# Row maxima of attention scores on TensorE: one 48-row product for each head, two banks at a time

**Trace summary.** One profiled execution on the slowest core, in us unless ns is written; L12 is line 12 of the kernel. 1 busy time (PEld: TensorE's weight loads), 2 busy tenths in 40 slices (PEclk: granted clock), 3 DMA queues, 4 the chain that ended last, 5 costly groups with the idle time before them and its releaser, 6 DMA issues.

```text
span 269.6 us, 4787 instructions
## 1 busy us (share of the span) xinstructions
PE 256.9 (95%) x1770; PEld 204.6 (76%) x1770; DVE 163.0 (60%) x337; ACT 171.5 (64%) x288; POOL 121.3 (45%) x131
## 2 busy tenths in 40 slices
PE   7888989989999999999999999989999999999994
PEld 2457756857877778767788888878888887989884
DVE  3379985965768666775482665654644663654653
ACT  8369588988995999999998383177333452232220
POOL 4274573996869739698569156433030000000000
PEclk9999999999999999999999999999999999999999
DMA  7892000000002006100207700000000009800002
GB/s 212 332 409 84 1 2 0 4 6 0 2 0 78 5 0 227 50 5 0 80 2 214 216 0 4 0 0 4 0 0 0 2 29 249 233 0 0 2 1 78
DMA packets 11575, 17.07 MB, mean 63 GB/s; under 512 B 1617, under 2 KB 7953, under 8 KB 11553
## 3 DMA queue, kind: packets, MB, share of 16 engines
q1 hardware_dynamic: 11552, 16.77, 19.3%
HBM read 15.62 MB, written 1.08 MB: 62 GB/s over the span
## 4 chain that ended last, share of the span: by engine, by line
PE 74%; ACT 8%; issue 6%; DVE 5%; DMA 4%; POOL 2%; DVEq 0%; ACTq 0%; POOLq 0%
PE bank L783 25%; PE bank L894 12%; PE bank L796 11%; PE bank L837 4%; PE bank L947 4%; PE bank L790 3%; PE bank L904 3%; PE bank L861 3%; PE bank L823 2%; PE bank L816 2%; PE bank L841 2%; DMA q_t<-negm_t 2%; DMA comb_b<-comb_dram 2%; ACT prob L525 1%; ACT q_t L511 1%
## 5 line engine op out<-in xcount | busy, mean ns | idle before, releaser
L409 POOL TENSOR_TENSOR prob_lo<-prob,prob_hi 128x1536 f16<-128x1536 f32 x16 | 50.3, 3150 | 8.6 <-ACT prob_hi L532 8.6
L783 PE MATMUL bank<-x_hi,w_hi 128*128 128x512 f32 x112 | 45.6, 407 | 0.5 <-DVE h_c L751 0.4
L783 PE MATMUL bank<-x_hi,w_lo 128*128 128x512 f32 x112 | 44.2, 395 | 0.0
L783 PE MATMUL bank<-x_lo,w_hi 128*128 128x512 f32 x112 | 44.1, 393 | 0.0
L765 DVE TENSOR_TENSOR h_lo<-h_c,h_hi 128x512 fp32r<-128x512 f32 x28 | 20.3, 732 | 27.2 <-ACT h_hi L575 27.1
L609 DVE TENSOR_REDUCE negm<-bank 128x2 f32<-128x512 f32 (+1 forms) x48 | 31.5, 685 | 5.0 <-PE bank L818 3.0
L894 PE MATMUL bank<-w_hi,h_hi 128*128 128x256 f32 x112 | 32.7, 292 | 0.4 <-DVE h_lo L765 0.4
L569 ACT ACTIVATE h_s<-bank 128x512 f32<-128x512 f32 x28 | 16.5, 595 | 25.0 <-PE bank L783 24.9
L894 PE MATMUL bank<-w_lo,h_hi 128*128 128x256 f32 x112 | 31.7, 283 | 0.0
L894 PE MATMUL bank<-w_hi,h_lo 128*128 128x256 f32 x112 | 31.7, 283 | 0.0
L575 ACT CAST h_hi<-h_c 128x512 fp32r<-128x512 f32 x28 | 17.2, 618 | 22.4 <-PE bank L894 14.0
(11 more groups left out here) (123 smaller groups left out, 540.3 us busy)
## 6 DMA issues: line engine op xcount, KB each, us to landing
w_raw<-w SPq DMA_DIRECT2D x3, 1792.0 KB, 8.9
comb_b<-comb_dram SPq DMA_DIRECT2D x8, 256.0 KB, 5.2
res<-x SPq DMA_DIRECT2D x4, 256.0 KB, 7.4
ctxt_s<-ctx_t SPq DMA_DIRECT2D x4, 256.0 KB, 5.5
ctx_s<-ctx SPq DMA_DIRECT2D x4, 256.0 KB, 5.6
out<-res SPq DMA_DIRECT2D x8, 128.0 KB, 3.1
comb_b<-comb_dram SPq DMA_DIRECT2D x4, 224.0 KB, 4.6
wqkv_s<-wqkv SPq DMA_DIRECT2D x1, 768.0 KB, 5.4
```

The lines of the kernel that those rows point to most:

```text
L409: eng.tensor_tensor(prob_lo[:, b % 2], prob[:, b % 2], prob_hi[:, b % 2], ALU.subtract)\
L783: ins = pe.matmul(dst, a(k), c(k), start=(k == 0 and i == 0), stop=(k == kt - 1 and i == 2))
```

**Old kernel.**

- time, median of 3: 271.42 us
- span of the profiled execution: 269.6 us
- TensorE products (PE) busy: 256.9 us, 95%
- TensorE weight loads (PEld) busy: 204.6 us, 76%
- VectorE (DVE) busy: 163.0 us, 60%
- ScalarE (ACT) busy: 171.5 us, 64%
- share of PE in the chain that ended last: 74%

**Reference program.**

```python
q, k, v = (heads(q), heads(k), heads(v))
q, k = _rope(q, cos, sin), _rope(k, cos, sin)
scores = jnp.einsum('bhqd,bhkd->bhqk', q, k) / math.sqrt(D)
scores = jnp.where(causal, scores, -jnp.inf)
attn = jax.nn.softmax(scores, axis=-1)
```

**Change tried.** The score product of a head reads the 48 partitions of that head alone, instead of 112 partitions with zeros for the other head. The products of the two heads of a pair stand next to each other and write two different banks. The even fill of two now issues the products of both fills, after a wait for the reductions of both banks; the causal product stays as it was, one for each fill, and the odd fill issues only that. A bank now holds the first or the second heads of several pairs, so VectorE writes its maxima with a step of two.

```diff
--- before.py
+++ after.py
@@ -603,9 +603,10 @@
                 bk = (ps_s if n < PAIRS // 2 else ps_st)[n % 2]
                 dve.wait_ge(s["sm_ps"], n + 1)
                 if f < PAIRS // 2:
-                    maxes = negm[:, 0, 4 * f:4 * f + 4]
+                    maxes = negm[:, 0, 8 * (f // 2) + f % 2:8 * (f // 2) + 8:2]
                 else:
-                    maxes = negm[:, 1, 2 * (f - PAIRS // 2):2 * (f - PAIRS // 2) + 2]
+                    h = 4 * ((f - PAIRS // 2) // 2) + f % 2
+                    maxes = negm[:, 1, h:h + 3:2]
                 dve.tensor_reduce(maxes, bk[:].rearrange("p (r k) -> p r k", r=maxes.shape[-1]), AX.X, ALU.max,
                                   negate=True).then_inc(s["sm_max"], 1)
 
@@ -805,25 +806,23 @@
             def row_maxima_scores(b, f):
 
                 n = FILLS * b + f
-                if n % FILLS >= 2:
-                    pe.wait_ge(s["sm_max"], n - 1)
-                bk = (ps_s if n < PAIRS // 2 else ps_st)[n % 2]
-                bank4 = bk[:].rearrange("p (r k) -> p r k", r=4)
-                bank2 = bk[:].rearrange("p (r k) -> p r k", r=2)
+                banks = ps_s if n < PAIRS // 2 else ps_st
+                if f % 2 == 0:
+                    if f:
+                        pe.wait_ge(s["sm_max"], n)
+                    first, rows = f < PAIRS // 2, (slice(0, KROWS), slice(SLOT, SLOT + KROWS))
+                    pairs = range(2 * f, 2 * f + 4) if first else range(f - PAIRS // 2, f - PAIRS // 2 + 2)
+                    q0, k1 = (0, P) if first else (P, S)
+                    for i, j in enumerate(pairs):
+                        for r in range(2):
+                            pe.matmul(banks[r][:, i * k1:(i + 1) * k1], q_t[rows[r], b % 2, j, r, q0:q0 + P],
+                                      k_t[rows[r], b % 2, j, 0:k1], start=(i == 0), stop=False, skip_group_check=True)
                 if f < PAIRS // 2:
-                    for i in range(4):
-                        j = 2 * f + i // 2
-                        pe.matmul(bank4[:, i], q_t[0:SHIFT, b % 2, j, i % 2, 0:P], k_t[0:SHIFT, b % 2, j, 0:P],
-                                  start=(i == 0), stop=False, skip_group_check=True)
-                    pe.matmul(bank4, ident_b[:], causal_b[:, None, :].broadcast_to([P, 4, P]), start=False, stop=True,
-                              skip_group_check=True).then_inc(s["sm_ps"], 1)
+                    diagonal, heads = banks[f % 2][:].rearrange("p (r k) -> p r k", r=4), 4
                 else:
-                    j = f - PAIRS // 2
-                    for r in range(2):
-                        pe.matmul(bank2[:, r], q_t[0:SHIFT, b % 2, j, r, P:S], k_t[0:SHIFT, b % 2, j, :],
-                                  start=(r == 0), stop=False, skip_group_check=True)
-                    pe.matmul(bank2[:, :, P:S], ident_b[:], causal_b[:, None, :].broadcast_to([P, 2, P]), start=False,
-                              stop=True, skip_group_check=True).then_inc(s["sm_ps"], 1)
+                    diagonal, heads = banks[f % 2][:].rearrange("p (r k) -> p r k", r=2)[:, :, P:S], 2
+                pe.matmul(diagonal, ident_b[:], causal_b[:, None, :].broadcast_to([P, heads, P]), start=False,
+                          stop=True, skip_group_check=True).then_inc(s["sm_ps"], 1)
 
             def scores(b, g, i):
```

**Effect.** Change in run time: +5.0%.

The changed kernel takes 284.21 us (median of 4 runs, 283.03 to 285.57) against 271.21 us for the kernel before. The ratio is 1.0498 with a 95% interval of 1.0458 to 1.0538: about 13 us slower.

The account below looks back on a forecast made before the run. The prediction took TensorE's in-order list and its row-maxima loop with VectorE as the bound. 271.4 us plus 6 us of waits minus 1.5 us of saved TensorE time gave about 276 us, range 270.0 to 280.5.

Parts of the forecast that it names:

- Step 1, the longer round: Row maxima: a round of products, causal product, reductions and hand-over takes 2.3 to 2.7 us, 0.4 to 0.8 us more.
- Step 2, the sum of the waits: TensorE's fills waiting for both reductions: about ten of 24 pairs follow closely enough, adding some 6 us.
- Step 4, what TensorE saves: Score products of two heads side by side: at most 7 of 14 us falls away; about 1.5 us was credited.
- The way to the other side: Row maxima: pairs overlap fully, listed work covers the longer round, about 4 us reach the end, 267.5 us; faster 0.18.

**Why the direction was right and the size too small.**

**The main cause.** The prediction had the kernel 4.5 us slower, at 276.0 us. It became 13 us slower, at 284.2 us, because two banks that had been filled in turn are now filled together. An even fill has to wait until both banks are reduced, and both reductions wait for products of both heads, so TensorE and VectorE take turns where they had overlapped. With that wait alone put into the old kernel it took 280.45 us against 270.92 us, 9.5 us more. With the products of both heads also issued ahead of the first reduction, still over 112 rows, it took 286.64 us, 6.2 us more again. The 48-row products side by side then gave 2 to 3 us back. With reductions of 0.29 instead of 0.68 us the changed kernel fell from 284.2 to 271.6 us, 1.8 us above the old kernel with the same short reductions.

**Step 1, the longer round: about right in size.** The prediction put a round of fill, causal product and two reductions at 2.3 to 2.7 us; the trace of the changed kernel has 2.37 us for rounds of eight products and 2.11 us, a little less than forecast, for rounds of four.

**Step 2, the sum of the waits: the step that failed.** The prediction said "about ten of the 24 pairs that follow so closely, so some 6 us" and so put the other pairs at nothing. In the trace of the changed kernel TensorE's fills waited 15 times for a reduction, 0.8 us on average and up to 1.6 us, 12.2 us in all; four of these waits, 5.2 us, lie in the third batch element. In the first, second and fourth batch elements the stretches of the row maxima lost 2.4 us (2.6 less 0.25 us by which the first fill already started later), 2.9 us up to the score products behind the shift (0.35 us of them a longer DMA of the shift, 3.63 against 3.28 us), and 1.3 us: together 6.6 us, already more than the forecast for all four. The third, where other work stands between most of the fills, lost 4.9 us. Such work did not cover the wait, because VectorE's list held steps between the two reductions of a pair that themselves waited for later products of TensorE. With the two fills and the two reductions of a pair set next to each other in that stretch alone, the changed kernel took 18.8 us for it instead of 22.2 us, against 17.3 us before the change: 3.4 of the 4.9 us came back.

**Step 3, a slower clock: not in the forecast.** After the waits in the first batch element TensorE's granted clock stood at 0.50 of full speed, its lower level of 1.2 GHz, from 39.00 to 41.20 us, and for parts of the stretches on either side. The profile of the changed kernel by stretch (stretch, length, busy time of PE, PEld, DVE, ACT, POOL with counts, granted clock, DMA share, GB/s):

```profile
36.00:39.00 3.00, 2.09 (x12) 0.76 (x12) 1.89 (x3) 0.69 (x3) 2.84 (x3) 0.85 0.01 3
39.00:41.20 2.20, 2.20 (x10) 1.89 (x11) 1.76 (x1) 1.47 (x3) 0.48 (x1) 0.50 0.02 4
```

Ahead of the fall TensorE had stood several times for a reduction, 0.8 to 1.1 us each. Eight transposes took 1.94 us there, where eight of the same line took 0.87 us at full clock later in the trace:

```profile
39.00 1.94 PE bank L946 x8
...
73.28 0.87 PE bank L946 x8
```

That is 1.1 us more, which fits the 1.1 us by which the second batch element's first fill is further behind (3.7 us) than the end of the stretch ahead of it (2.6 us). That the one is the whole reason for the other, no run shows. The kernel before had its clock at 1.00 throughout its profiled execution.

**Step 4, what TensorE saves: the overlap came, the saving did not.** The prediction allowed up to 7 us of saved TensorE time and gave back 1.5 us. The two heads do run side by side, weight loads included: eight 48-row products side by side take 0.59 us, as long as four that are not, and four take 0.43 us, as long as two that are not. But each round pays for going to 48-row products and back. With 48-row products that did not stand side by side, groups of four and of two took 0.59 and 0.43 us instead of 0.40 and 0.24 us, 0.19 us more in both, and the causal product behind them 0.09 us more: about 0.28 us a round. The eight products of a round in the changed kernel took 0.59 us; without the 0.19 us that would be, by estimate, 0.40 us for eight, as long as four took before. Where nothing waits, a round of the changed kernel reads like this in its chain:

```profile
122.53 0.43 PE bank L818 x4
122.95 0.33 PE bank L824 x2
```

That is 0.76 us against 2 x (0.24 + 0.13) = 0.74 us before. A round of eight products is 0.59 us with 0.54 us for its two causal products, 1.13 us against 2 x (0.40 + 0.23) = 1.26 us. Over 8 rounds of eight and 16 of four products that is 8 x 0.13 - 16 x 0.02 = about 0.7 us in all instead of 7. When the products of the changed kernel were put back to 112 rows, with everything else kept, it took 286.64 us, so side by side was worth 2 to 3 us within this order of issue, where eight 112-row products behind a wait took 1.11 us and eight 48-row products 0.66 us. With 48-row products that did not stand side by side, and the old waits, the kernel took 279.5 us: the change of shape, paid 48 times, cost nearly as much as the wait alone.

**The way to the other side** (full overlap, and the work between fills covers the longer round, 267.5 us) failed although the pairs did overlap: the change of shape used the saving up, and the work between fills did not cover the round.

**What to carry to other kernels.**

When two buffers are filled together, they are one buffer: count the wait for the slowest reader of both, and look in the reader's own list for what stands between its two reads, because that is now part of the wait. Before packing small products side by side, price the change of product shape on both ends; with four or eight products a group it used up nearly all of the gain here. Work that is listed between two fills hides a wait here only as far as none of it holds up the awaited read on the other engine.

**What the runs showed of the hardware.**

Going from 128-row to 48-row products costs a fixed time on TensorE: groups of four and of two products were both 0.19 us longer, and the 128-row product behind them was 0.09 us longer, in the kernel with 48-row products that did not stand side by side. The Trainium skill, "TensorEngine Tiling (Array Packing)", section "Tiling Modes", states that changing the tiling mode drains TensorE; the trace agrees that there is a fixed price for each change, about 0.28 us both ways, at full clock.

Products of two heads on partitions 0 to 47 and 64 to 111, into two banks, ran fully side by side: eight took 0.59 us, as long as four that did not stand side by side. The same section of the Trainium skill states that different tiles can load weights and multiply in parallel; the trace agrees, with weight loads of 32-bit type.

A few waits of about 1 us each were followed by a stretch of 2.2 us at the 1.2 GHz level, and the mean granted clock of the changed kernel's runs was 0.976 (284.74 and 285.57 us) or 0.994 (283.03 and 283.67 us). With the wait alone, TensorE's waits were shorter in total, 8.8 us, and the clock stood at 1.00 in the same place. So lost overlap may cost a second time, in a stretch that the change does not touch; that the waits brought the clock down is likely but not shown by a run of its own.
